# State scan and output stage of a delta-rule layer merged into one block, the output work placed between the steps of the scan

**Profile.** How to read it: one execution, slowest core, us unless ns; L and a number is a source line. 1 busy time by engine, 2 the same in 40 slices (tenths; PEclk the granted TensorE clock), 3 DMA queues, 4 the chain that set the end, 5 groups by cost and what they waited for, 6 DMA issues and landing times. The chain is left out here.

```text
span 3310.5 us, 107730 instructions
## 1 busy us (share of the span) xinstructions
PE 2453.9 (74%) x42096; PEld 1819.2 (55%) x42096; DVE 2013.1 (61%) x5544; ACT 1330.2 (40%) x3183; POOL 980.1 (30%) x1247
## 2 busy tenths in 40 slices
PE   4988897347888884674677488888887169999990
PEld 2555555345555553553344355555555159999980
DVE  2377888945666663454821477777776665555547
ACT  2666675335666663442500144344443002222223
POOL 0222232113555552111000222222211016666650
PEclk7999998555555555877777699999997589999995
DMA  3357797774444435655289322222221612222218
GB/s 100 139 188 263 260 322 256 281 279 100 103 96 107 102 90 157 200 183 189 115 350 370 99 75 93 83 86 92 92 89 66 219 27 89 85 86 84 51 34 308
DMA packets 350551, 497.37 MB, mean 150 GB/s; under 512 B 119901, under 2 KB 269680, under 8 KB 345673
## 3 DMA queue, kind: packets, MB, share of 16 engines
q1 hardware_dynamic: 260040, 274.57, 25.7%
q0 software_dynamic: 67584, 177.02, 16.4%
q10 hardware_dynamic: 22784, 44.11, 3.6%
HBM read 311.69 MB, written 190.46 MB: 152 GB/s over the span
## 5 line engine op out<-in xcount | busy, mean ns | idle before, releaser
L1106 ACT ACTIVATE ss_write_ps<-ss_state,ss_gammas 128x64 f32<-128x64 f32 x1024 | 263.2, 302 | 196.6 <-DVE ss_state L1154 196.6
L2866 PE MATMUL se_up_ps<-se_xT,se_w 128*128 128x128 f32 x2176 | 266.5, 276 | 0.0
L477 PE MATMUL dc_rows_ps<-dc_weights,dc_hT 128*128 128x512 f32 x512 | 259.0, 630 | 7.6 <-ACT dc_rows L606 6.3
L2874 PE MATMUL se_y_ps<-se_w,se_aT 128*128 128x256 f32 x1088 | 257.2, 379 | 0.0
L2931 DVE COPY se_w<-mx_weights 128x2048 f32 x136 | 168.0, 1237 | 144.2 <-issue 132.7
L2866 PEld LDWEIGHTS se_up_ps<-se_xT,se_w 128*128 128x128 f32 x2176 | 255.1, 193 | 0.2 <-DVE se_w L2931 0.2
L2829 POOL DMA_INDIRECT scratch_picked<-se_y,se_give x136 | 200.5, 1475 | 67.7 <-issue 51.9
L2823 POOL DMA_INDIRECT se_xs<-scratch_h,se_take x136 | 141.6, 1041 | 256.5 <-DVE se_take L2948 240.8
L1154 DVE TENSOR_TENSOR ss_state<-ss_write_ps,ss_block_mask 128x128 f32<-128x128 f32 x512 | 129.9, 291 | 135.0 <-PE ss_write_ps L1071 135.0
L1028 POOL DMA_DIRECT2D scratch_solved_u<-ss_solved x256 | 135.8, 530 | 247.4 <-DVE ss_solved L1149 225.7
L1071 PE MATMUL ss_write_ps<-ss_solved,ss_k_rows 16*64 16x64 f32 x4096 | 180.9, 322 | 37.5 <-DVE ss_solved L1149 36.7
(11 more groups left out here) (393 smaller groups left out, 5548.0 us busy)
## 6 DMA issues: line engine op xcount, KB each, us to landing
scratch_rows<-dc_rows POOLq DMA_DIRECT2D x64, 512.0 KB, 6.5
scratch_vw<-dc_out POOLq DMA_DIRECT2D x64, 512.0 KB, 6.0
ex_w<-in_w_all SPq DMA_DIRECT2D x32, 1024.0 KB, 19.9
dc_c_rows<-scratch_rows SPq DMA_DIRECT2D x64, 384.0 KB, 5.7
w_first<-in_w_all SPq DMA_DIRECT2D x24, 1024.0 KB, 19.6
ss_wq_rows<-scratch_vw SPq DMA_DIRECT2D x128, 128.0 KB
scratch_picked<-wa_zeros ACTq DMA_DIRECT2D x32, 512.0 KB, 3.2
cb_y<-scratch_picked SPq DMA_DIRECT2D x32, 512.0 KB, 9.1
```

What stands on the lines that cost most here:

```text
L477: mm = pe.matmul(to, hT[i][:, k, :], weights[:, k, columns], start=(k == 0), stop=(k == HALVES - 1), skip_group_check=True)
L1106: ins = act.activation(write_ps[b][:, k, 0:WIDTH], state[b][:, k, :], ACT.Copy, scale=gammas[i][:, b, k, c:c + 1])
L2866: mm = pe.matmul(up_ps[i % 2][:, c * P:(c + 1) * P], w[i % (2 * AHEAD)][:, k * DFF + c * P:k * DFF + (c + 1) * P], xT[i % 2][:, k, :], sta ...
L2874: mm = pe.matmul(y_ps[i % 2][:, 0:DIM], aT[i % 2][:, c, :], w[i % (2 * AHEAD)][:, HALVES * DFF + c * DIM:HALVES * DFF + (c + 1) * DIM], st ...
```

**Old kernel.**

| what | value |
|---|---|
| median of 3 | 3310.39 us |
| profiled execution | 3312.24 us, span 3310.5 us |
| state scan, first to last step | 756 to 1254 us of the span |
| output stage, with its start | 1254 to 1545 us |
| busy over the span | PE 2453.9, DVE 2013.1, ACT 1330.2, POOL 980.1 us |
| TensorE clock in the scan | 0.50 of full speed |

**Reference program.**

```python
def step(state, inp):
    q_t, k_t, v_t, a_t, b_t = inp
    state = a_t[..., None, None] * state
    stored = jnp.einsum('bhij,bhj->bhi', state, k_t)
    delta = b_t[..., None] * (v_t - stored)
    state = state + jnp.einsum('bhi,bhj->bhij', delta, k_t)
    o_t = jnp.einsum('bhij,bhj->bhi', state, q_t)
    return (state, o_t)
...
_, outs = jax.lax.scan(step, state0, (qT, kT, vT, aT, bT))
out = jnp.moveaxis(outs, 0, 1)
var = jnp.mean(out * out, axis=-1, keepdims=True)
out = out * jax.lax.rsqrt(var + 1e-06) * rms_w
out = out.reshape(b, s, E)
gate = jax.nn.silu(x @ Wgate)
return out * gate @ Wout
...
x = x + ga * _L0_attn_ref(h, L0_attn_Wq, ...)
```

**Modification.** The two stages become one block. A pair of token tiles is now tile m of both batches, and its output work is spread over the scan tiles m+2 to m+4, in pieces that follow the reads (slot 0) or the writes (slot 1) of a step. Solved rows still go through DRAM. The gate of all tiles is loaded into SBUF at the start and goes through silu in the first two tiles. The two multiplications by the norm and the gate move from VectorE to GpSimd. Two PSUM banks serve all: one for transpositions, one for mixing and projection. Four more rounds without steps follow the last scan tile.

```diff
...
-def build_state_scan(nc, d, gamma_last):
+def build_scan_and_outputs(nc, d, gamma_last):
 
     N = TILE_CHUNKS
+    T = CHUNK
+    PAIR = BATCH_TILES // 2
+    PIECES = BATCH_TILES // 2
+    MIX_SLOTS = {(1, 0): (0, 2), (1, 1): (2, 7), (2, 0): (7, 9), (2, 1): (9, 14), (3, 0): (14, 16), (3, 1): (16, 21), (4, 0): (21, 23), (4, 1): (23, 28), (5, 0): (28, 32)}
+    TURN_SLOTS = {(4, 1): (0, 0), (5, 0): (0, 1), (5, 1): (1, 0), (6, 0): (1, 1)}
+    PROJECT_SLOTS = {(6, 1): (0, 0), (7, 0): (0, 1), (7, 1): (1, 0), (0, 0): (1, 1)}
...
+        gate = sb("gate", [P, BATCH_TILES, BATCH, DIM])
...
+        turn_ps = ps("turn_ps", [P, BATCH, HALVES, P])
...
+        row_ps = ps("row_ps", [P, BATCH, DIM])
...
+                def load_gate(j):
+                    eight = slice(j * BATCH_TILES // 4, (j + 1) * BATCH_TILES // 4)
+                    for b in range(BATCH):
+                        sync.dma_start(gate[:, eight, b, :], d["rows"].rearrange("(b i p) f -> b p i f", b=BATCH, p=P)[b, :, eight, 3 * DIM:4 * DIM]).then_inc(gate_in[j], 16)
...
+                def store_x(tile, i, ii):
+
+                    sync.wait_ge(x_ready, at(tile - 3))
+                    sync.sem_inc(going_on, 1)
+                    sync.dma_start(unit_tiles(d["x1"], tile - 4), x[i][:, :, :]).then_inc(x_out[i], 16)
+
+                def load_solved(m, i):
+
+                    if not first_unit(m, 2):
+                        sync.wait_ge(mixed, at(m - 1))
+                        sync.sem_inc(going_on, 1)
+                        sync.wait_ge(summed, at(m - 1))
+                        sync.sem_inc(going_on, 1)
+                    sync.dma_start(u[i][:, :, :], unit_tiles(d["solved_u"], m)).then_inc(u_in[i], 16)
+                    sync.dma_start(read[i][:, :, :], unit_tiles(d["solved_q"], m)).then_inc(read_in[i], 16)
+
...
 
                 def tile_pair(ii, left):
                     for i in both:
                         tile = ii * 2 + i
-
+                        if has_unit(tile, 4):
+                            store_x(tile, i, ii)
                         for b in range(BATCH):
                             sync.wait_ge(state_written[b], at((tile + 1) * N))
                         if left > 3 + i:
                             load_wq(tile + 3, 1 - i)
                         if left > 2 + i:
                             load(tile + 2, i)
+                        if has_unit(tile, 2):
+                            load_x(tile - 2, i, ii - 1)
+                        if has_unit(tile, 1):
+                            sync.wait_ge(out_done[1 - i], (ii + i) * STORES)
+                            sync.sem_inc(going_on, 1)
+                            load_solved(tile - 1, 1 - i)
+                        if left > 1 + i:
+                            load_qkd(tile + 1, 1 - i)
...
+                load_gate(0)
+                load_qkd(0, 0)
                 sync.wait_ge(turned, at(SETS))
                 load_wq(2, 0)
-                with sync.Fori(0, PAIR - 2) as ii:
+                for j in range(1, 4):
+                    load_gate(j)
...
+                tile_pair(0, 6)
+                tile_pair(1, 6)
+                with sync.Fori(2, PAIR - 2) as ii:
                     tile_pair(ii, 6)
...
+                def multiply(m, i):
+                    heads = o[i][:, :, :].rearrange("p n (h e) -> p (n h) e", e=HEAD)
+                    pool.wait_ge(rms_ready, at(m + 1))
+                    pool.tensor_tensor(heads, heads, spread(rms[:, :], HEAD), ALU.mult).then_inc(scaled, 1)
+                    pool.wait_ge(scaled, at(m + 1))
+                    pool.tensor_tensor(o[i][:, :, :], o[i][:, :, :], gate[:, bass.ds(m, 1), :, :].rearrange("p a n f -> p (a n) f"), ALU.mult).then_inc(o_ready, 1)
+
+                def tile_pair(ii, last=False):
                     for i in both:
-                        store(ii * 2 + i, i)
+                        tile = ii * 2 + i
+                        pool.wait_ge(u_ready[0], at((tile + 1) * N))
+                        store_solved(pool, tile, i, 0, out_done[i])
+                        if has_unit(tile, 2):
+                            multiply(tile - 2, i)
+                        if not (last and i == 1):
+                            pool.wait_ge(u_ready[1], at((tile + 1) * N))
+                            store_solved(pool, tile, i, 1, out_done[i])
...
+                def mix(m, i, ii, first, end):
+
+                    if first == 0:
+                        pe.wait_ge(u_in[i], at(ii * 16))
+                        pe.wait_ge(blocks_ready, at(m + 1))
+                        if not first_unit(m, 2):
+                            pe.wait_ge(x_ready, at(m - 1))
+                        pe.sem_inc(begun, 1)
+                    for nh in range(first, end):
+                        n, h = divmod(nh, HEADS)
+                        for j in range(4):
+                            tokens = slice(32 * j, 32 * j + 32)
+                            mm = pe.matmul(row_ps[tokens, n, h * HEAD:(h + 1) * HEAD], blocks[i][tokens, n, h, :, :].rearrange("p c t -> p (c t)"),
+                                           u[i][tokens, n, h * HEAD:(h + 1) * HEAD], start=True, stop=True, skip_group_check=True)
+                    if end == BATCH * HEADS:
+                        mm.then_inc(mixed, 1)
+
+                def turn_o(m, i, n, k, copied):
+
+                    if n == 0 and k == 0:
+                        pe.wait_ge(o_ready, at(m + 1))
+                        pe.wait_ge(wq_low, at(copied))
+                        pe.wait_ge(wq_high, at(copied))
+                    mm = pe.transpose(turn_ps[:, n, k, :], o[i][:, n, k * P:(k + 1) * P], ident[:, :])
+                    if n == BATCH - 1 and k == HALVES - 1:
+                        mm.then_inc(o_turned, 1)
+
+                def project(m, i, n, k, last_mixed):
+
+                    if n == 0 and k == 0:
+                        pe.wait_ge(oT_ready, at(m + 1))
+                        pe.wait_ge(summed, at(last_mixed + 1))
+                    mm = pe.matmul(row_ps[:, n, :], oT[i][:, n, k, :], w_gated[:, n, k, :], start=(k == 0), stop=(k == HALVES - 1), skip_group_check=True)
+                    if n == BATCH - 1 and k == HALVES - 1:
+                        mm.then_inc(projected, 1)
+
+                def outputs_part(tile, i, ii, c, slot):
+
+                    if (c, slot) in MIX_SLOTS and has_unit(tile, 2):
+                        mix(tile - 2, i, ii, *MIX_SLOTS[c, slot])
+                    if (c, slot) in TURN_SLOTS and has_unit(tile, 3):
+                        turn_o(tile - 3, 1 - i, *TURN_SLOTS[c, slot], (tile + 2) * SETS if has_unit(tile + 1, 0) else BATCH_TILES * SETS)
+                    if (c, slot) in PROJECT_SLOTS and c > 0 and has_unit(tile, 3):
+                        project(tile - 3, 1 - i, *PROJECT_SLOTS[c, slot], tile - 2 if has_unit(tile, 2) else BATCH_TILES - 1)
+                    if (c, slot) == (0, 0) and has_unit(tile, 4):
+                        project(tile - 4, i, *PROJECT_SLOTS[c, slot], 0)
...
+                            if turning and 1 <= c <= SETS:
+                                turn(tile + 1, 1 - i, ii + i, c - 1, 1, 0)
+                            outputs_part(tile, i, ii, c, 0)
...
+                            if turning and c < SETS:
+                                turn(tile + 1, 1 - i, ii + i, c, 0, 0 if first_unit(tile, 4) else tile - 3)
+                            outputs_part(tile, i, ii, c, 1)
...
+                def silu(e):
+                    if e % 4 == 0:
+                        act.wait_ge(gate_in[e // 4], at(16 * BATCH))
+                    act.activation(gate[:, 2 * e:2 * e + 2, :, :], gate[:, 2 * e:2 * e + 2, :, :], ACT.Silu).then_inc(silued, 1)
+
+                def outputs_part(tile, i, ii, c):
+
+                    if c == 0 and has_unit(tile, 2):
+                        make_block(tile - 2, i, ii, 1)
+                    if c == 2 and has_unit(tile, 3):
+                        root(tile - 3)
+                    if c == 5 and has_unit(tile, 1):
+                        make_block(tile - 1, 1 - i, ii + i, 0)
+                    if c == 6 and has_unit(tile, 3):
+                        copy_o(tile - 3, 1 - i)
+                    if c == 7 and has_unit(tile, 2):
+                        square(tile - 2, i)
+                    if isinstance(tile, int) and tile < 2:
+                        silu(tile * N + c)
...
+                def outputs_part(tile, i, ii, c, slot):
+
+                    if (c, slot) in ((0, 0), (1, 1)) and has_unit(tile, 3):
+                        reduce(tile - 3, slot)
+                        if slot == 1:
+                            variances(tile - 3)
+                    if (c, slot) == (0, 1) and has_unit(tile, 4):
+                        add_x(tile - 4, i, ii - 1)
+                    if (c, slot) == (2, 1) and has_unit(tile, 3):
+                        invert(tile - 3)
+                    if (c, slot) in ((5, 1), (6, 0)) and has_unit(tile, 2):
```

(187 more changed lines are left out.)

278 lines of the change are left out of this document (41 added, 237 removed).

**Estimate beforehand.** Serial scan tiles, lengthened by output work and the late solved-rows wait, bound the merged stage: 30 x 31 = 930, plus 55 and 35, gives 1020 against 789 us, +231 less some 15 for overlap; predicted 3525 us, range 3440 to 3610.

**Outcome.** Change in run time: +10.7%.

| | before | after |
|---|---|---|
| median | 3310.6 us (4 runs) | 3663.24 us (4 runs, 3662.74 to 3670.81) |
| ratio | | 1.107, 95% interval 1.105 to 1.109 |
| scan and outputs, of the profiled execution | 789 us | 1141.5 us (757 to 1898.5) |

A forecast was written before the change was run, and what follows sets the result against it.

The forecast's parts named there:

- The main cause of the slowdown: Start of each tile: solved rows requested 10.7 us in, landing at 15 us; PE waits in order, recurrence stands still 11 us.
- the price of TensorE's work: Output work moved into scan steps: 173.28 us of PE at clock 0.75 becomes 260 us at 0.50, 8.1 us a tile.
- The growth of 5.5 us a tile: Scan tile: 8.1 us of added PE work less 2.0 us held by gaps, so a tile grows to 21 us.
- The gaps: PE's idle time in the scan, (498.00 - 433.44) / 32, was to hold 2.0 us of added work a tile.
- The two ends: First two tiles 55 us, with eight 1 MB gate loads and all of silu there; drain after the scan 35 us.
- The 15 us I took off for overlap: Whole merged stage: some 15 us taken off the +231 us loss for overlap.
- 1 us a tile for pieces that finish meanwhile: Scan tile: 1 us off about 32 us, for pieces of the others finishing meanwhile, leaving 31 us.
- The other side: Solved rows land before PE asks: tiles 21 us, stage 720 us, kernel 3241 us; chance of faster 0.07.

**Why the direction was right and the size too small.**

The forecast was +215 us; it became +353 us. Point by point:

- **The main cause of the slowdown was foreseen, and the runs show it.** The solved rows that the mixing needs are requested by SyncE behind 21 other DMAs of a round that starts only when the last tile ends. Request and landing were forecast at 10.7 and 15 us into the tile; in the trace the request leaves 11.3 us and the rows arrive 14.6 us after the round starts, and PE, in order, holds back the state chain for 9.6 us a tile, 279.4 us in all (forecast 11 us a tile, 330 us). With the loads of the solved rows put first in the round and nothing else changed, the wait was down to 4.3 us in all and the kernel took 3399.33 instead of 3663.24 us. That is 264 of the 353 us. With most of the mixing and the projection left out, the same move was worth 328 us (3504.76 against 3177.04 us).
- **The step that failed is the price of TensorE's work.** I scaled the output stage's 173.28 us of PE by the stage's mean clock, 0.75 / 0.50, to 260 us, 8.1 us a tile. PE's busy time in scan and drain together rose by 312.0 + 25.0 = 337 us, 77 us more than priced. Two things were wrong in that price. The first is the clock: 0.75 is the mean over time, with the starts and waits in it. In windows of 1 us, PE was busy for 115 us at clock 1.00, 48 us at 0.50 and 10 us in windows with both; weighted by that busy time the clock was 0.84, and the price 173.28 x 0.84 / 0.50 = 292 us. The second is that the work is now cut in short pieces, and these cost more at the same clock of 0.50. The output stage did 8 projections in a row in 3.62 us, 0.45 us each (1.89 us at clock 1.00), and 128 matmuls of the mixing in 1.90 us, 15 ns each:

```profile
1346.00:1349.70 3.70, 3.70 (x14) 2.51 (x14) 2.60 (x6) 2.35 (x5) 0.00 (x0) 0.50 0.51 142
1346.11 3.62 PE L1319 MATMUL do_y_ps<-do_w_gated,do_oT 128*128 128x256 f32 x8
1352.59 1.89 PE L1319 MATMUL do_y_ps<-do_w_gated,do_oT 128*128 128x256 f32 x8
1285.52 1.90 PE L1300 MATMUL do_mix_ps<-do_u,do_blocks 32*32 32x16 f32 x128 [4.52 <-issue]
```

  Between the steps a pair of projections takes 1.22 us, 0.61 us each, and 16 and 40 matmuls of the mixing take 0.41 and 0.73 us, together 20 ns each:

```profile
1147.87 1.22 PE L1225 MATMUL ss_row_ps<-ss_w_gated,ss_oT 128*128 128x256 f32 x2
1135.44 0.41 PE L1205 MATMUL ss_row_ps<-ss_u,ss_blocks 32*32 32x16 f32 x16
1136.82 0.73 PE L1205 MATMUL ss_row_ps<-ss_u,ss_blocks 32*32 32x16 f32 x40
```

  A pair cut from 256 to 16 columns still took 0.61 us, half of the 1.22. So the doubling (mixing 82.2 to 165.0 us, projection 74.0 to 152.7, transpositions 25.5 to 58.7) is not the clock alone, and the 45 us between 292 and 337 go with the short pieces (up to 10 of them are the scan's own reads, writes and transpositions, 465 us by line before and 475 after). No run changes the length of the pieces alone, so this part is read from the rows and not shown by an experiment. The growth of 5.5 us a tile that the forecast used was also rounded down from 8.1 - 2.0 = 6.1.
- **The gaps were sized about right.** Of the 593.7 us that the scan grew, 279.4 are the wait for rows, 312.0 PE work, 41.2 pauses and 12.7 the wait for the first gate load; these make 645, so the gaps took in some 52 us of work, where I had counted 2.0 us a tile, 65 us.
- **A term was missing: PE pauses at the turn of its loop.** At each of the 12 turns of the loop over pairs of tiles (13 rounds) PE stands still for 2.2 us before a read and 1.2 us within the next writes, with no semaphore to wait for, 41.2 us in all. With fewer matmuls in the loop they are gone (last section).
- **The two ends.** The first two tiles were priced at 55 us and took 52 (757 to 809), with the wait of 12.7 us for the gate in them. The drain was priced at 35 us and took 50 (1848.7 to 1898.5), some 7 of them in three more pauses of PE. The 15 us I took off for overlap, and 1 us a tile for pieces that finish meanwhile, were not to be had: a tile without pauses took 34.07 us, 10.02 of them waiting, so 24.1 and not 21 or 20 of work. The whole stage was forecast at 1020 - 15 = 1005 us and took 137 more: the 30 tiles from 809 to 1848.7 us took 34.7 us each instead of 31 (work 24.0 instead of 20, pauses 1.4 that were not counted, the wait 9.3 instead of 11), which is 110 us, the drain and the overlap are 15 us each, and the start gave back 3. That the wait was forecast too long, 330 us for 279, hid by luck some 50 us of the error in the work.
- **The other side.** Rows that arrive in time were said to make 3241 us, faster than before. They were made to arrive in time, and the kernel took 3399 us, still 2.6% slower: even without the wait the change loses. Only with most of the mixing and the projection left out was it faster (3177 us), and that kernel no longer does the whole work.

Cause of the loss: the late request, 264 us. The rest, 89 us, is TensorE work that costs more between the steps than it did in a stage of its own. With the rows first, the scan was still 333 us longer than before (830.7 against 498.0 us: 315 us more of PE's work and 52 us of pauses, less what the gaps took in), and with a drain of 47 us that is 380 us against the 291 us stage that it replaces.

**What to carry to other kernels.**

When a load is added to a queue that issues in order, count what stands ahead of it and when that round may start, and put the request that an in-order engine on the critical chain will stop for at the head. Work moved into the gaps of a slow chain is priced at the clock of the chain: weight the old stage's clock by the engine's busy time (0.84 here) and not by time (0.75), and take the price of a piece from a row with pieces as short as the new ones. And what fills a gap beyond its size is paid in full, whatever share of the span the engine is idle.

**What the runs showed of the hardware that was not expected.**

The pauses of PE at the turn of its loop went with the number of instructions that the loop holds. The row counts give 532 matmuls and transpositions for a tile in the changed kernel ((4096 + 4096 + 256 + 128 + 8192 + 256) / 32), each with a weight load, so 2128 a round of two tiles. With the mixing cut to 36 of 128 it is 348 a tile, or 1392 a round. Before the change it is (4096 + 4096 + 256) / 32 = 264, or 1056. Waits and register instructions are not in these counts. In the table, "rows first" and "rows late" say whether SyncE loads the solved rows first in its round or behind the others, and the narrow projection writes 16 of 256 columns.

| kernel | PE instructions a round | pauses of PE over 1 us in the scan, us | packets of the instruction queue q8 |
|---|---|---|---|
| before | 1056 | none | 61 |
| changed | 2128 | 40.4 (23) | 205 |
| rows first | 2128 | 51.7 (25) | 206 |
| rows first, narrow projection | 2128 | 65.7 (24) | 205 |
| rows first, less mixing and projection | 1392 | none | 62 |
| rows late, less mixing and projection | 1392 | none | 62 |

Such a pause in the run with the rows first, once before a read at the turn of the loop and once in the midst of 16 writes:

```profile
1124.08 0.66 PE L1252 MATMUL ss_read_ps<-ss_state,ss_wq 128*32 128x64 f32 x16 [2.35 <-issue]
...
1125.82 0.48 PE L1262 MATMUL ss_write_ps<-ss_solved,ss_k_rows 16*64 16x64 f32 x6
1128.36 0.62 PE L1262 MATMUL ss_write_ps<-ss_solved,ss_k_rows 16*64 16x64 f32 x10 [2.06 <-issue]
```

The packets of the queue that carries instructions, for the changed kernel and for the one with the rows late and less mixing and projection:

```profile
q8 instruction: 205, 3.36, 0.4%
```

```profile
q8 instruction: 62, 1.02, 0.1%
```

The kernel with the narrow projection has the same count of instructions as the changed one and less work in them, and it pauses more; with less mixing besides, the pauses are gone. That speaks for the count and against the time of the work. That a pause is a fetch of instructions is inferred from the counts and the packets; no row ties one to the other. (Before the change, PE paused for 26.7 us in the mixing of the output stage, outside the scan, also with nothing to wait for; no run tells what these pauses are.) The Trainium skill, page Runtime: NRT & Kernel Launch, section Instruction fetch mechanics, gives PE's instruction memory as 128 KiB or 2048 instructions, refilled in blocks of 16 KiB, of 256 instructions, and says that a taken branch whose target isn't in the current window of two such blocks waits until the block is fetched by DMA. The runs agree with the size and with the blocks: 2128 instructions pause and 1392 do not, and 3.36 MB in 205 packets are 16.4 KB each. They do not agree with a window of two blocks for PE: loops of 1056 and 1392 instructions are more than four and five blocks long and turn without a pause, and here the measurement decides. Where between 1392 and 2128 the limit lies no run here shows.
